# Head attention over experts: one query-key product per head, value weights split during an earlier stage, gates for pairs of tiles

## Time and profile before

| What | Value |
|---|---|
| median of three timed runs | 1631.4 us |
| profiled execution, own time | 1630.0 us |
| its span | 1628.3 us |
| TensorE, VectorE, ScalarE, GpSimd busy over the span | 87%, 72%, 54%, 45% |
| 1200 to 1300 us: TensorE, VectorE, ScalarE, GpSimd busy | 97.12, 86.90, 73.56, 60.21 us |
| granted clock, same stretch | 1.00 |
| chain that ended last: TensorE, VectorE, ScalarE | 21%, 7%, 1% of the span |
| 1200 to 1550 us: heads put through (171 value products of L1809, two a head) | 85.5, or 4.09 us each |
| the 19 gate operations of a tile, sum of their means | 6.4 us |

### The profile page before, as it was taken

One profiled execution on the slowest core, in us unless ns is written; L12 is line 12 of the kernel. 1 busy time (PEld: TensorE's weight loads), 2 busy tenths in 40 slices (PEclk: granted clock), 3 DMA queues, 4 the chain that ended last, 5 costly groups with the idle time before them and its releaser, 6 DMA issues. The chain is left out here.

```text
span 1628.3 us, 36589 instructions
## 1 busy us (share of the span) xinstructions
PE 1421.2 (87%) x10404; PEld 1066.8 (66%) x10404; DVE 1176.2 (72%) x2957; ACT 876.4 (54%) x2756; POOL 728.5 (45%) x949
## 2 busy tenths in 40 slices
PE   2899999688799869999999566569999999999998
PEld 1566666477699847777777222256777777777775
DVE  6699999693000148888887677758988988888888
ACT  1466666322233236666665132268776777677765
POOL 0488778202100413333332575216655656566664
PEclk7899999797899989999999755569999999999999
DMA  2222221122444312222221000042000000000000
GB/s 82 69 72 71 71 71 58 36 85 97 130 150 154 104 38 60 58 58 58 58 55 46 0 1 0 20 142 73 3 4 2 2 2 4 2 2 2 4 2 4
DMA packets 102380, 79.41 MB, mean 49 GB/s; under 512 B 9860, under 2 KB 98648, under 8 KB 102168
## 3 DMA queue, kind: packets, MB, share of 16 engines
q1 hardware_dynamic: 81142, 57.36, 12.6%
q10 hardware_dynamic: 19618, 18.00, 3.3%
q0 software_dynamic: 1536, 3.15, 0.7%
HBM read 48.72 MB, written 12.78 MB: 38 GB/s over the span
## 5 line engine op out<-in xcount | busy, mean ns | idle before, releaser
L1911 ACT ACTIVATE f_scaled<-psum,f_gate 128x128 f32<-128x128 f32 x1024 | 279.6, 389 | 63.5 <-DVE f_gate L2030 32.6
L2064 DVE SCALAR_TENSOR_TENSOR f_acc<-psum,f_gate,f_acc 128x128 f32<-128x128 f32 x960 | 259.5, 343 | 33.6 <-PE psum L1811 32.7
L1957 POOL TENSOR_TENSOR consts<-f_scaled 128x512 f32<-128x512 f32 x128 | 166.0, 1297 | 200.6 <-ACT f_scaled L1911 198.6
L1443 ACT ACTIVATE d_prob<-d_prob,d_ntop 128x257 f32<-128x257 f32 x256 | 128.1, 501 | 106.2 <-DVE d_ntop L1381 104.0
L1309 PE MATMUL psum<-ctx_all,d_qbd 128*128 (+1 forms) x512 | 127.6, 393 | 7.2 <-DMA d_mask_rows<-mask_dram 5.8
L1376 DVE TENSOR_TENSOR d_prob<-psum,d_mask_rows 128x514 f32<-128x514 f32 x128 | 88.2, 689 | 48.7 <-PE psum L1309 48.3
L1809 PE MATMUL psum<-f_w_hi,f_xs_lo 128*128 128x512 f32 x256 | 115.7, 452 | 5.3 <-ACT f_scaled L1911 4.8
L1809 PE MATMUL psum<-f_w_hi,f_cT_lo 128*128 128x512 f32 x256 | 114.6, 448 | 1.2 <-DVE f_acc L2064 0.8
L1292 POOL TENSOR_TENSOR d_invrep<-d_inv,consts 128x128 f32<-128x128 f32 x64 | 25.5, 399 | 199.6 <-DVE d_inv L1416 152.8
L1309 PEld LDWEIGHTS psum<-ctx_all,d_qbd 128*128 128x128 f32 x512 | 93.6, 192 | 28.5 <-issue 9.3
L738 PE MATMUL psum<-convw,p_ctxT 128*128 128x128 f32 x768 | 103.3, 287 | 4.6 <-PEq L1007 3.7
(11 more groups left out here) (302 smaller groups left out, 3411.9 us busy)
## 6 DMA issues: line engine op xcount, KB each, us to landing
ctx_all<-a_ctxT ACTq DMA_DIRECT2D x64, 129.5 KB, 2.2
p_ctxT<-ctx_all SPq DMA_DIRECT2D x64, 129.5 KB, 2.0
d_mask_rows<-mask_dram SPq DMA_DIRECT2D x64, 128.5 KB
a_ctx_in<-in_ctx SPq DMA_DIRECT2D x64, 128.0 KB, 2.2
v_dram<-p_v ACTq DMA_DIRECT2D x64, 128.0 KB, 2.3
c_w<-in_L_ffn_W SPq DMA_DIRECT2D x32, 256.0 KB
d_v<-v_dram SPq DMA_DIRECT2D x64, 128.0 KB
wall<-in_L_ffn_v_w SPq DMA_DIRECT2D x4, 512.0 KB, 4.0
```

What stands on the lines that cost most here:

```text
L1443: ins = nc.scalar.activation(prob[:, j % 2, g, :], prob[:, j % 2, g, :], ACT.Exp, bias=ntop[:, j % 2, g:g + 1], accum_out=total[:, j % 2, ...
L1911: a = nc.scalar.activation(scaled[:, (k - VL) % 2, e, :], psum[:, V_BANK + f, FP * (e % 4):FP * (e % 4 + 1)], ACT.Copy, scale=gate[:, (k - ...
L1957: nc.gpsimd.tensor_tensor(half, scaled[:, c, 0:4, :], scaled[:, c, 4:8, :], ALU.add).then_inc(v_half, 1)
L2064: ins = nc.vector.scalar_tensor_tensor(acc[:, e % 4], part, g, acc[:, e % 4], ALU.mult, ALU.add)
```

```diff
 conv_cross_attention:
+            # sync, j == 2 of each tile
+                            wait_count(sp, lo_made, i)
+                            sp.dma_start(whole.rearrange("p (e q) -> p e q", e=HG),
+                                         st.dram["L1_ffn_v_w"][bass.ds(HG * i, HG)].rearrange("e p q -> p e q")
+                                         ).then_inc(part_in, 16)
+            # gpsimd, j == 1 of each tile
+                            pool.wait_ge(part_in, 16 * i)
+                            nc.gpsimd.tensor_copy(weight_part(st.wv_hi, i - 1), whole).then_inc(hi_made, 1)
+            # vector, j == 1 of each tile
+                            dve.wait_ge(hi_made, i)
+                            nc.vector.tensor_tensor(weight_part(st.wv_lo, i - 1), whole, weight_part(st.wv_hi, i - 1),
+                                                    ALU.subtract).then_inc(lo_made, 1)
 new, behind the layer norm of the last stage:
+class HeadProducts:
...
+    def tensor(self, pe, kept):
+        nc, st = self.nc, self.st
+        pe.wait_ge(self.w_in, 32)
+        for half in range(2):
+            for w, banks in ((self.qw, self.Q_AT), (self.kw, self.K_AT)):
+                for k in range(4):
+                    h = 4 * half + k
+                    mm = nc.tensor.transpose(st.psum[:, banks[half], PT * k:PT * (k + 1)],
+                                             w[:, FP * h:FP * (h + 1)], st.ident)
+            mm.then_inc(self.w_turned, 1)
+        for half in range(2):
+            pe.wait_ge(self.w_kept, 2 * half + 2)
+            for k in range(4):
+                h = 4 * half + k
+                mm = nc.tensor.matmul(st.psum[:, self.M_AT[half], D * k:D * (k + 1)],
+                                      self.turned_w[:, 0, PT * h:PT * (h + 1)],
+                                      self.turned_w[:, 1, PT * h:PT * (h + 1)], start=True, stop=True)
+            mm.then_inc(self.m_done, 1)
+    # vector: copies four turned banks (128x512) to SBUF, then the two banks of products
 switch_head_ffn, tensor:
-                            if isinstance(i, int) and i == 0:
-                                pe.wait_ge(lo_done, h + 1)
...
-                            nc.tensor.matmul(psum[:, QK_BANK, 0:PT], qw[:, FP * h:FP * (h + 1)], xt,
-                                             start=True, stop=True)
-                            nc.tensor.matmul(psum[:, QK_BANK, PT:2 * PT], kw[:, FP * h:FP * (h + 1)], xt,
+                            nc.tensor.matmul(psum[:, QK_BANK, 0:PT], product[:, D * h:D * (h + 1)], xs[:, k // FH],
                                              start=True, stop=True).then_inc(qk_done, 1)
...
-                                                      qk[:, c, 0, L * b:L * (b + 1)], qk[:, c, 1, L * b:L * (b + 1)],
+                                                      qk[:, c, L * b:L * (b + 1)], xs[:, par, L * b:L * (b + 1)],
 scalar:
-                            nc.scalar.activation(qk[:, k % 2].rearrange("p a t -> p (a t)"),
-                                                 psum[:, QK_BANK, 0:2 * PT], ACT.Copy).then_inc(qk_kept, 1)
+                            nc.scalar.activation(qk[:, k % 2], psum[:, QK_BANK, 0:PT], ACT.Copy).then_inc(qk_kept, 1)
...
-                        if isinstance(i, int) and i == 0:
+                        if isinstance(i, int) and i == 0 and k < FH:
                             act.wait_ge(chunk_in[k % 2], 16 * (k // 2 + 1))
                             nc.scalar.activation(w_hi[:, k], whole[k % 2], ACT.Copy).then_inc(hi_done, 1)
 gpsimd:
+                        if k % FH == XL and is_live(i, k, XL - FH):
+                            t = 2 * i + k // FH + 1
+                            wait_count(pool, s_done, FH * (t - 1))
+                            nc.gpsimd.tensor_copy(xs[:, (k // FH + 1) % 2], xnT_room[:, bass.ds(t * PT, PT)]
+                                                  ).then_inc(heads_of.xs_put, 1)
 vector:
-        GATE_PARTS = {0: (0,), 2: (1,), 3: (2,), 5: (3,), 6: (4,), 7: (5,)}
+        GATE_PARTS = {0: (0,), 2: (1,), 3: (2,), 4: (3,), 5: (4,), 6: (5,), 7: (6,), 15: (7,)}
...
-                            for part in GATE_PARTS.get(k % FH, ()):
-                                make_gates(2 * i + k // FH, k // FH, part)
+                            for part in GATE_PARTS.get(k, ()):
+                                make_gates(i, part)
```

More of the change, by code:

```diff
@@ L1239, in conv_cross_attention @@
         qbd = sb("qbd", [PT, 2, NH, L])
-        prob = sb("prob", [PT, 2, HG, S])
+        prob = st.xnT_pad[:].rearrange("p b l -> p (b l)")[:, 0:2 * HG * S].rearrange(
+            "p (c g s) -> p c g s", c=2, g=HG)
         ntop = sb("ntop", [PT, 2, HG])
@@ L1244, in conv_cross_attention @@
         invrep = sb("invrep", [PT, 2, HG, 32])
-        pT = sb("pT", [PT, 2, 2, HALF, SF, PT])
+        pT = st.xn_flat.rearrange("p (c a g t k) -> p c a g t k", c=2, a=2, g=HALF, t=SF)
         plT = sb("plT", [HG, 2, PT])
@@ L1259, in conv_cross_attention, with weight_part @@
         LEFT_AT = PT
+        whole = st.convw[:].rearrange("p a t d -> p (a t d)")[:, 0:HG * D]
+        part_in, hi_made, lo_made = map(sem, ("part_in", "hi_made", "lo_made"))
+        def weight_part(a, u):
+            return a[:, bass.ds(HG * D * u, HG * D)]
         TL, PV, NORM = 1, 2, 3
@@ L1275, in step @@
                                          ).then_inc(load_done[j], 16)
+                        if j == 2 and live_tile(i, 0):
+                            wait_count(sp, lo_made, i)
+                            sp.dma_start(whole.rearrange("p (e q) -> p e q", e=HG),
+                                         st.dram["L1_ffn_v_w"][bass.ds(HG * i, HG)].rearrange("e p q -> p e q")
+                                         ).then_inc(part_in, 16)
                 steps(sp, step)
@@ L1294, in step @@
                                                     ).then_inc(invrep_done, 1)
+                        if j == 1 and live_tile(i, 1):
+                            pool.wait_ge(part_in, 16 * i)
+                            nc.gpsimd.tensor_copy(weight_part(st.wv_hi, i - 1), whole).then_inc(hi_made, 1)
                 steps(pool, step)
@@ L1703, in rope_self_attention, with __init__, gpsimd, vector @@
         clear_counts(nc, sems)
+class HeadProducts:
+    Q_AT, K_AT, M_AT = (6, 7), (0, 1), (6, 7)
+    def __init__(self, nc, st, qw, kw, turned_w, product, w_in, xs, sem):
+        self.nc, self.st, self.qw, self.kw, self.turned_w, self.product = nc, st, qw, kw, turned_w, product
+        self.w_in, self.xs = w_in, xs
+        self.w_turned, self.w_kept, self.m_done, self.m_kept, self.xs_put = map(sem, (
+            "w_turned", "w_kept", "m_done", "m_kept", "xs_put"))
+    def gpsimd(self, pool, kept):
+        pass
+    def tensor(self, pe, kept):
[16 more added lines that the diff above has]
+            mm.then_inc(self.m_done, 1)
+    def vector(self, dve):
+        nc, st = self.nc, self.st
+        for half in range(2):
+            dve.wait_ge(self.w_turned, half + 1)
+            if half == 0:
+                nc.vector.tensor_copy(self.xs[:, 0], st.xnT_flat[:, 0:PT]).then_inc(self.xs_put, 1)
+            for a, banks in ((0, self.Q_AT), (1, self.K_AT)):
+                nc.vector.tensor_copy(self.turned_w[:, a, 512 * half:512 * (half + 1)], st.psum[:, banks[half], :]
+                                      ).then_inc(self.w_kept, 1)
+        for half in range(2):
+            dve.wait_ge(self.m_done, half + 1)
+            nc.vector.tensor_copy(self.product[:, 512 * half:512 * (half + 1)], st.psum[:, self.M_AT[half], :]
+                                  ).then_inc(self.m_kept, 1)
 def switch_head_ffn(nc, st):
@@ L1724, in switch_head_ffn @@
         kw = st.qT[:, FH * FP:2 * FH * FP]
-        CHUNKS = 2 * FH
-        w_hi = sb("w_hi", [PT, CHUNKS, FE * D], F32R)
-        w_lo = sb("w_lo", [PT, CHUNKS, FE * D], F32R)
+        w_hi = sb("w_hi", [PT, FH, FE * D], F32R)
+        w_lo = sb("w_lo", [PT, FH, FE * D], F32R)
+        wv_hi, wv_lo = (a[:].rearrange("p (h c) -> p h c", h=FH) for a in (st.wv_hi, st.wv_lo))
         whole = [a[:, 0:FE * D] for a in st.spare_weights]
@@ L1736, in load_chunk @@
         def load_chunk(sp, c):
-            name = "L1_ffn_v_w" if c < FH else "L1_ffn_o_w"
-            of_head = slice(FE * (c % FH), FE * (c % FH + 1))
             sp.dma_start(whole[c % 2].rearrange("p (e q) -> p e q", e=FE),
-                         st.dram[name][of_head].rearrange("e p q -> p e q")).then_inc(chunk_in[c % 2], 16)
+                         st.dram["L1_ffn_o_w"][FE * c:FE * (c + 1)].rearrange("e p q -> p e q")).then_inc(chunk_in[c % 2], 16)
         logits_done = sem("logits_done")
@@ L1763, in probabilities @@
                 nc.scalar.activation(routing[:, 512 * k:512 * (k + 1)], psum[:, LOGIT_BANK + k, :], ACT.Sigmoid)
-        layer_norm(nc, st, "n5", stats_made=True, loads=load_weights, on_group=logits, on_scalar=probabilities)
+        scaled = sb("scaled", [PT, 2, FE, FP])
```

(63 more changed lines are left out.)

1 line of the change is left out of this document (removed).

## The result

The changed kernel took 1670.06 us in the median of four runs (1668.02 to 1674.68), against 1631.17 us before: slower by 2.5%, ratio 1.0248, 95% interval [1.0218, 1.0279]. The profiled execution took 1668.02 us with a span of 1666.2 us.

A forecast was written before the change was run, and what follows sets the result against it. The prediction took TensorE to set the pace in the last stage (97.12 of 100 us busy), with VectorE close behind at 86.90. Its terms, -25 - 4 + 6.5 + 6, gave about -17 us, or 1614 us, range 1597 to 1632 us.

The forecast's parts named there:

- The cross-attention's term: Cross-attention: 16 subtractions on VectorE near 0.66 us each and 16 loads of 256 KB ahead of values cost 6 us.
- Other side: Strongest slower case: steps gain nothing, loads delay cross-attention a microsecond per tile, 1640 us; slower by over 0.5% chance 0.10.
- The other half of that sentence: Last stage, in the slower case: the even tile's doubled gates hold VectorE back for the whole pair, so steps gain nothing.
- One product fewer in each step: Last stage: removing one 128-column product of 0.25 us per step saves 32 us over 128 steps, all on TensorE's path.
- Gates for two tiles at once: Last stage: pair gates take about 8.5 us for 12.8, nearly all in the even tile; VectorE limits there, giving back 7 us.
- The start of the last stage: Start of last stage: loses the splitting of eight chunks, about 4 us, and gains a chain behind the layer norm, 6 to 7 us.
- Splitting 8 chunks fewer: Last stage, steps 8 to 15: no longer splitting eight chunks takes about 4 us off the path.
- The head products: Start of last stage: transposes, copies and 24 products behind the layer norm add 6 to 7 us, summed as 6.5.
- The last stage as a whole: Last stage: 25 us saved in the steps after the gates' give-back, plus 4 us from splitting fewer chunks.

## Why the prediction was wrong

The forecast was 1614 us and faster; the kernel took 1670.06 us and was slower, ratio 1.0248 [1.0218, 1.0279].

**The main cause of the outcome** is where the new load of value weights stands in SyncE's program. In the cross-attention it comes between the loads of a tile's third and fourth batch, behind a wait for VectorE's subtraction of the part before. While SyncE stands there, the next batch's values and mask are not asked for. TensorE stopped at this place 15 times, for 26.0 us together, the stage grew from 287.0 to 338.7 us, and this is more than the whole loss of 37.9 us in the span. With that load moved one batch later and nothing else changed, the kernel took 1623.54 us (ratio to before 0.9959 [0.9944, 0.9975]) and the stage 292.2 us. The two moved arrays are not to blame: with them still moved and the weight work out of the cross-attention, the stage took 287.6 us.

Of these 46.5 us about half is idle time of TensorE and half is clock. The stage in the changed kernel, then in the one with the load moved (us from start to end; its length; busy time and number of instructions of TensorE, its weight loads, VectorE, ScalarE and GpSimd; granted clock, DMA share, GB/s):

```profile
598.00:937.00 339.00, 301.09 (x2346) 232.69 (x2347) 256.81 (x481) 185.68 (x658) 95.94 (x139) 0.93 0.24 61
```

```profile
600.00:893.00 293.00, 279.35 (x2348) 219.75 (x2348) 256.28 (x481) 184.73 (x658) 96.17 (x139) 0.99 0.28 71
```

For the same products TensorE was idle 24.3 us longer and busy 21.7 us longer, at a mean clock of 0.93 where it had 0.99. From 710 to 720 us the clock was 0.60 and from 755 to 770 us 0.66, so that for part of them the engine ran at the lower of its two levels, 1.2 GHz, each time after one of the stops. The Trainium skill, "TensorE: Matmul & The Clock Gate", section "What's actually happening", says that the clock is throttled by default and that activity releases it. The trace agrees in part: six of the 15 stops (1.68 to 1.97 us) were followed by a stretch at the lower clock, and nine (1.09 to 1.85 us) were not, with the clock at 1.00 from 800 to 900 us in spite of five of them.

**The cross-attention's term (forecast +6 us, measured +51.7) is the step that failed.** The prediction counted 16 subtractions at 0.66 us and 16 loads as 256 KB of traffic ahead of a batch's values. It saw the traffic and put the wait in front of it at nothing, although the diff shows both in two adjacent lines. What it did count came out near its figure: with the load one batch later, loading and splitting the weights in the cross-attention cost 4.6 us (292.2 us against 287.6 us with that work moved back to the last stage). Two of the figures behind it were off and hardly mattered. The subtractions took 1.54 us each, over twice the count, and yet, with the load well placed, moving them from VectorE to GpSimd shortened the stage only from 292.2 to 289.9 us. And VectorE's 87% busy time is the last stage's; in the cross-attention it was 82.56 of 100 us.

**Other side.** The sentence on the strongest way to a slower kernel named loads that delay the cross-attention by a microsecond per tile, and 1640 us. It had the right stage and the right loads, but neither the wait nor the clock, and the size was too small: 51.7 us over 16 tiles are 3.2 us per tile. The other half of that sentence, that the steps of the last stage would gain nothing, did not come about.

**One product fewer in each step (forecast -32 us on TensorE's path).** The price was nearly right: an undisturbed step went from 3.86 to 3.64 us, so 0.22 us, or 28 us over 128 steps. But only the undisturbed steps shrink fully, and few stay undisturbed: 58 of 96 steps in the middle of the stage ran at 3.86 us before, and 19 of 96 at the shorter 3.63 us once there was one product and the gates were made for each tile. Most others took 3.68 to 3.75 us, in some of them because the context product now waited 0.1 us for VectorE. And the 24 steps longer than 4.1 us, mostly those in which TensorE stops for VectorE or runs at the lower clock behind such a stop, gave nothing (118.1 us before, 119.4 us with one product). So "all on TensorE's path" was wrong. With one product, the early split and the gates made for each tile, the last stage took 541.1 us against 560.8 before: 19.7 us, of which 4.1 us are the early split's, so 15.6 us and not 28 for the product and its smaller eviction.

**Gates for two tiles at once (forecast: 7 us given back).** The direction was right, and the size 4.5 us: 541.1 us with the gates made for each tile, 545.6 us for pairs. The working behind it was loose. The ratio of 425 to 280 ns would make 9.7 us of one tile's 6.4 us, not 8.5; the wide operations of a pair took 9.1 us in the changed kernel. And 3.9 against 3.7 us over 64 steps would give back 13 us, not 7, so that the nearness is partly luck. VectorE had less work in all (9.1 us in place of 12.8 a pair), but in the even tile two of the wide operations took 1.33 and 0.83 us in front of the subtraction that TensorE was waiting for.

**The start of the last stage.** Splitting 8 chunks fewer gave 4.1 us, as forecast (4 us). The head products were put at 6.5 us, and the stretch from the end of the cross-attention to the first query product grew by 3.0 us; in the other kernels that have them it was 1.8 to 5.2 us longer than before.

**The last stage as a whole** was forecast at -25 - 4 us from its first query product on and came to -15.2 us. With the load moved, the kernel is faster by 0.4%, so the forecast of 1614 us would have been 10 us too low even without the main miss. The early split is no part of that gain: with the value weights loaded and split in the last stage as before, and the rest of the change kept, the kernel took 1623.01 us.

## What to carry to other kernels

A load that is put into a queue's program between loads that are needed soon is priced by the wait in front of it, not by its bytes: everything behind it in the program stands too. When a prefetch for a later stage is added, put it and its wait behind the urgent loads of the same step; one position later was worth 46.5 us of the stage here, though the wait itself was still there. Then compare what the early work saves later with what it costs where it now stands: here 4.1 us against 4.6 us. And when TensorE is relieved of work, count the gain only for the steps in which nothing else ends last.

## What the runs showed of the hardware that was not expected

The subtraction of 128x512 took 1.53 or 1.54 us on VectorE in 15 of 16 cases, and 0.69 us in the last, when GpSimd was idle:

```profile
943.05 0.69 DVE L1439 TENSOR_TENSOR wv_lo<-convw,wv_hi 128x512 fp32r<-128x512 f32 x1 [0.49 <-POOL wv_hi L1310]
```

In one of the 15, GpSimd's multiplication ran from 662.94 to 663.99, and the subtraction from 663.00 to 664.54; 0.69 us counted back from its end is 663.85, near the end of GpSimd's. The Trainium skill, "SBUF — State Buffer", section "SBUF: two separate sides", says that GpSimd and a VectorE operation with two SBUF inputs take a shared pair of ports as an exclusive lock for a whole instruction. These rows agree, and so do the gate operations of 128x256 with two SBUF inputs that took 1.33 and 0.83 us, where others of that shape took 0.42 us. GpSimd's operations at that place:

```profile
1388.27 1.27 POOL L2028 TENSOR_TENSOR consts<-f_scaled 128x512 f32<-128x512 f32 x1 [1.31 <-ACT f_scaled L1978]
1389.62 0.78 POOL L2031 TENSOR_TENSOR consts<-consts 128x256 f32<-128x256 f32 x1
```

VectorE's two began at 1388.50 and 1389.86, each a little behind one of GpSimd's, and each ended 0.29 us after it. A row of the same size with an input in PSUM, such as the copy of 128x512 that took 0.66 us in the cross-attention, is then no price for such an operation beside a busy GpSimd.

The other surprise is how short a stop can go with a lower clock. In the kernel before, TensorE stood still for 2.02 us up to 1326.46, and in the 5.41 us behind it the granted clock was 0.68, where an undisturbed step takes 3.86 us. It does not follow each time: of 15 stops of 1.1 to 2.0 us in the changed cross-attention, six were followed by the lower clock. A stop of that size then cost more than its own length.
